# Queries and keys of the next head pair: eight transfers issued together, or twelve smaller ones issued step by step

**Profiler page.** The page is one execution under the profiler, slowest core; times in us unless marked ns, Lnnn a source line. Parts: engine busy times, 40 slices in busy tenths (PEclk is TensorE's granted clock), DMA queues, the critical chain, the costliest instruction groups (busy, mean ns, idle before and its releaser), DMA issues.

```text
span 4157.4 us, 85530 instructions
## 1 busy us (share of the span) xinstructions
PE 3899.3 (94%) x33280; PEld 2599.7 (63%) x33280; DVE 2551.6 (61%) x5117; ACT 2126.7 (51%) x3606; POOL 1310.2 (32%) x1158
## 2 busy tenths in 40 slices
PE   7999999999979999999999999999999999999998
PEld 6888888888745555555555555555555555655554
DVE  5434343434267666676767677776767667676765
ACT  3222222222156556565656566565656566565654
POOL 0000000000034444444444444444444444444443
PEclk9999999999989999999999999999999999999999
DMA  5535353535344434444344434434443444434441
GB/s 207 212 151 213 150 215 148 216 147 218 142 115 103 107 89 101 117 103 105 91 105 104 108 100 112 112 85 108 101 115 89 105 98 117 108 90 112 100 108 46
DMA packets 186714, 517.10 MB, mean 124 GB/s; under 512 B 19200, under 2 KB 19200, under 8 KB 186368
## 3 DMA queue, kind: packets, MB, share of 16 engines
q1 hardware_dynamic: 186368, 512.31, 42.8%
HBM read 310.91 MB, written 201.33 MB: 123 GB/s over the span
## 4 chain that ended last, share of the span: by engine, by line
PE 40%; issue 13%; DVE 12%; ACT 7%; DMA 0%; SPq 0%; DVEq 0%; ACTq 0%
PE s_ps L658 11%; PE t_ps L672 10%; PE o_ps L688 10%; PE y_ps L700 9%; DVE s_ps L597 9%; ACT probs L558 3%; ACT pT L564 3%; DVE low L597 1%; DVE pT L608 1%; ACT oT_hi L572 1%; DVE xy L621 1%; DMA k_hl<-qk_scratch 0%; DVE oT_lo L615 0%; DVEq L60 0%; SPq L477 0%
## 5 line engine op out<-in xcount | busy, mean ns | idle before, releaser
L530 POOL TENSOR_SCALAR probs<-probs,recip 128x1024 f32<-128x1024 f32 x1024 | 1151.0, 1124 | 2810.1 <-DVE recip L603 2810.1
L558 ACT ACTIVATE probs<-s_ps,low 128x1024 f32<-128x1024 f32 x1024 | 1142.7, 1116 | 888.7 <-DVE low L597 830.5
L597 DVE CUSTOM_DVE_ANT_0 s_ps<-s_ps,mask 128x1024 f32<-128x1024 f32 x1024 | 1254.4, 1225 | 114.3 <-PE s_ps L658 114.3
L608 DVE COPY pT<-t_ps 128x512 f32<-128x512 f32 x1024 | 698.3, 682 | 745.2 <-PE t_ps L672 744.9
L672 PEld LDWEIGHTS t_ps<-ident,probs 64*128 64x128 f32 x16384 | 653.8, 140 | 689.3 <-issue 638.5
L688 PE MATMUL o_ps<-pT,v_sb 128*64 128x512 f32 x4096 | 1011.7, 613 | 10.1 <-issue 9.4
L672 PE MATMUL t_ps<-ident,probs 64*128 64x64 f32 x16384 | 722.5, 226 | 168.2 <-ACT pT L564 108.8
L658 PE MATMUL s_ps<-k_hl,q_hh 64*128 64x512 f32 x4096 | 741.6, 432 | 39.7 <-DMA k_hl<-qk_scratch 24.6
L564 ACT COPY pT<-t_ps 128x512 f32<-128x512 f32 x1024 | 594.2, 580 | 237.3 <-PE t_ps L672 234.6
L688 PEld LDWEIGHTS o_ps<-pT,v_sb 128*64 128x64 f32 x4096 | 252.4, 137 | 387.4 <-issue 359.9
L658 PEld LDWEIGHTS s_ps<-k_hl,q_hh 64*128 64x128 f32 x4096 | 341.7, 190 | 149.1 <-ACT probs L558 76.8
(11 more groups left out here) (58 smaller groups left out, 3823.5 us busy)
## 6 DMA issues: line engine op xcount, KB each, us to landing
qk_scratch<-hi_out SPq DMA_DIRECT2D x128, 512.0 KB, 2.6
qk_scratch<-lo_out SPq DMA_DIRECT2D x128, 512.0 KB, 2.6
q_hh<-qk_scratch SPq DMA_DIRECT2D x128, 512.0 KB, 6.4
q_ll<-qk_scratch SPq DMA_DIRECT2D x128, 512.0 KB, 9.7
k_hl<-qk_scratch SPq DMA_DIRECT2D x256, 256.0 KB, 11.6
xs<-in_x SPq DMA_DIRECT2D x16, 2048.0 KB, 9.1
v_scratch<-v_out SPq DMA_DIRECT2D x16, 2048.0 KB, 13.6
v_sb<-v_scratch SPq DMA_DIRECT2D x64, 512.0 KB, 3.4
```

The source lines that it names most:

```text
L530: nc.gpsimd.tensor_scalar(probs[:, j, :], probs[:, j, :], recip[:, j:j + 1], 1.0, ALU.mult, ALU.mult).then_inc(normed, 1)
L558: nc.scalar.activation(probs[:, j, :], s_ps[k % 2][:, :], ACT.Exp, bias=low[:, j:j + 1], scale=-1.0, accum_out=total[:, j:j + 1]).then_inc ...
L597: nc.vector.tensor_tensor_reduce(ps, ps, mask[:, qt, :], 1.0, 3.0e38, ALU.add, ALU.min, low[:, j:j + 1]).then_inc(masked, 1)
L608: nc.vector.tensor_copy(pT[:, half, hd, :, (2 * (qt % 4) + 0) * HD:(2 * (qt % 4) + 1) * HD], t_ps[0][:, :].rearrange("p (t n) -> p t n", t ...
```

**Starting point.**

| | before |
|---|---|
| median of 3 runs | 4158.93 us |
| profiled execution, its own time | 4159.02 us |
| span of the profile | 4157.4 us |
| PE matmul busy | 3899.3 us (94%) |
| DVE busy | 2551.6 us (61%) |
| ACT busy | 2126.7 us (51%) |
| POOL busy | 1310.2 us (32%) |
| mean granted clock of TensorE | 0.988 |
| moved by DMA | 517.10 MB, mean 124 GB/s |

**Task.**

```python
h = jnp.maximum(_layernorm(x, axis=-1), 0.0)
q = (h @ Wq + bq).reshape(b, n, H, HD)      # k and v alike
scores = jnp.einsum('bqhd,bkhd->bhqk', q, k) / jnp.sqrt(jnp.float32(HD))
scores = scores + (1.0 - adj)[None, None, :, :] * -1000000000.0
attn = jax.nn.softmax(scores, axis=-1)
out = jnp.einsum('bhqk,bkhd->bqhd', attn, v).reshape(b, n, d)
return x + out @ Wo + bo
```

**Modification.** The eight transfers of a pair (four of 512 KB, four of 256 KB) become twelve of 256 KB. The part `n` of the next pair is issued in step `n` of the current one, for the steps 0 to 11, in place of all parts at the end of the pair before. The wait for the last scores of the pair before stands ahead of part 0 alone; the other parts have no wait of their own. The bytes are the same. The two pairs that are loaded before the first step are loaded in twelve parts as well.

```diff
+    QK_PARTS = 12
...
-            def load_qk(b, pair):
+            def load_qk(b, pair, n):
+
                 QHI, QLO, KHI, KLO = range(4)
-                top, bottom = slice(0, HD), slice(HD, P)
-                left, right = slice(0, BANK), slice(BANK, N)
-                for dst, rows, i in ((q_hh, top, QHI), (q_hh, bottom, QHI), (q_ll, top, QLO), (q_ll, bottom, QLO)):
-                    sp.dma_start(dst[rows, pair % 2].bitcast(F32),
-                                 qk_d[b, pair, i].rearrange("(h p) n -> p h n", h=2)).then_inc(qk_loaded[pair % 2], 16)
-                for rows, cols, i, keys in ((top, left, KHI, left), (bottom, left, KHI, right), (top, right, KLO, left), (bottom, right, KLO, right)):
-                    sp.dma_start(k_hl[rows, pair % 2, :, cols].bitcast(F32),
-                                 qk_d[b, pair, i, :, keys].rearrange("(h p) n -> p h n", h=2)).then_inc(qk_loaded[pair % 2], 16)
+                par = pair % 2
+                tops = (slice(0, HD), slice(HD, P))
+                if n < 8:
+                    hd, low, rows = n // 4, n // 2 % 2, tops[n % 2]
+                    sp.dma_start((q_hh, q_ll)[low][rows, par, hd].bitcast(F32),
+                                 qk_d[b, pair, (QHI, QLO)[low], hd * HD:(hd + 1) * HD]).then_inc(qk_loaded[par], 16)
+                else:
+                    low, h = (n - 8) // 2, n % 2
+                    sp.dma_start(k_hl[tops[h], par, :, low * BANK:(low + 1) * BANK].bitcast(F32),
+                                 qk_d[b, pair, (KHI, KLO)[low], :, h * BANK:(h + 1) * BANK]
+                                 .rearrange("(h p) n -> p h n", h=2)).then_inc(qk_loaded[par], 16)
...
-                    if k % (2 * UT) == 2 * UT - 1 and not (last and pair >= PAIRS - 2):
-                        wait_apart(sp, scored, b * BT + (k + 1), sp_passed)
-                        load_qk(b + (pair + 2) // PAIRS, (pair + 2) % PAIRS)
+                    n = k % (2 * UT)
+                    if n < QK_PARTS and not (first and pair == 0) and not (last and pair == PAIRS - 1):
+                        if n == 0:
+                            wait_apart(sp, scored, b * BT + k, sp_passed)
+                        load_qk(b + (pair + 1) // PAIRS, (pair + 1) % PAIRS, n)
...
-            load_qk(0, 0)
+            for n in range(QK_PARTS):
+                load_qk(0, 0, n)
             load_v(0, 0)
-            load_qk(0, 1)
+            for n in range(QK_PARTS):
+                load_qk(0, 1, n)
...
-                    pe.wait_ge(qk_loaded[par], b * (128 * PAIRS // 2) + 128 * (k // (4 * UT) + 1))
+                    pe.wait_ge(qk_loaded[par], b * (16 * QK_PARTS * PAIRS // 2) + 16 * QK_PARTS * (k // (4 * UT) + 1))
```

**After the run.** The kernel now needs 1.5% less time.

The changed kernel takes 4098.83 us, the median of 4 runs (4092.43 to 4100.31), against 4159.26 us for the kernel before, the median of 4 runs (4158.02 to 4163.33). The ratio is 0.985, with a 95% interval of 0.9833 to 0.9867: 60.4 us less. The profiled execution took 4099.86 us with a span of 4098.3 us.

What follows compares the result with a forecast made beforehand. PE was taken to bound the second stage. The first pairs' stops, 22.9 us or about 32 us with the clock, would shrink by some 60%, 19 us, other costs staying within 1 or 2 us: 4140 us, range 4108 to 4167.

Steps and rivals of the forecast that it cites:

- what bounds the kernel, and what the loads cost: Second stage: PE is the limit, no pair waits for data; instruction transfers queue among loads, stopping PE 68.7 us.
- the factor for the clock: PE's stops in the second stage: each costs about 1.4 times its length, as the granted clock there is 0.89.
- the place alone: Each batch's first pair: a store delays part 8, the burst shrinks from 3 MB to 2 MB, some 60% goes: 19 us.
- The second pair: Each batch's second pair: everything is spread, but no stop followed a burst there before, as the projection runs beside it.
- the sentence on the third and fourth pair: A batch's third and fourth pair: parts follow at once, so burst, bytes and about the issue time stay; no gain.
- the way to a slower kernel: Remaining bursts: shifted phases or more, smaller transfers raise stops by a half, 32 us against 19 gained; slower: chance 0.13.

**Why the prediction was wrong.**

The prediction was 4140 us, within 4108 to 4167; measured were 4098.83 us. The direction was right, the size a third of what came (19 us forecast, 60.4 measured).

**The main cause of the outcome.** PE stood still for its own next instructions, whose transfer started late while the queries and keys of the next pair were issued and not yet moved. All 36 stops of the kernel before come at one place of a block of 256 instructions, and each ends 1.2 to 1.7 us after a packet of instructions has landed. The change halves the rate at which SP hands over the 2 MB of queries, since an issue took SP 0.6 us for 256 KB as for 512 KB. So less data is outstanding when PE's instructions are wanted: the median time from the issue of a transfer of keys to its landing fell from 11.6 to 7.5 us. PE's idle time for issue fell from 68.7 to 24.8 us, and less of the time after it ran at half the clock. With the twelve transfers issued all at once, where the eight had stood, the kernel took 4105.07 us; with the eight old ones unchanged and SP's issue stretched by three tiny transfers behind each large one it took 4067.56 us, and the idle time for issue was 4.9 us.

**Right: what bounds the kernel, and what the loads cost.** The prediction said that no pair waits for its data, that PE's stops fall into the loads, and that instructions queue among the data there. That held, as far as a trace can show a queue: with the same eight transfers each behind a wait of its own step, so that they do not pile up, the stops sank to 0.8 us and the time to 4066.37 us.

**Right: the factor for the clock.** A stop was priced at 1.4 times its length. Measured: 60.4 us gained for 43.9 us of stops, 1.38. Between the profiled executions of the other kernels and that of before it lies between about 1.2 and 1.5.

**Near in time, partly by luck: the place alone.** The prediction gave 19 us to the first pair of each batch, whose keys wait behind a store: 22.9 us of stops there, of which some 60% should go. The stops there were 22.2 us. With the eight old transfers put into the steps of the change, the kernel gained 15.3 us, and the first pairs 14.1 us of their time; but their stops fell only to 15.3 us, by 31%. In the full change the first pairs gained 25.9 us; with the twelve transfers all at once, which is the split without the place, they gained 21.8 us. The second pair was said to have no stops; it had 1.6 us.

**The step that failed** was the sentence on the third and fourth pair: that there "the burst stays whole, with the same bytes and about the same issue time". The bytes are the same, but not the issue time. It took the issue to go with the bytes. The eight transfers' timeline had two of 512 KB in 1.25 us and four of 256 KB in 2.56 us: 0.6 us each, for the one size as for the other. Four transfers more had to cost 2.5 us more, and did: 7.6 us or more in place of 5.2. That was to be read from the profile before. These two pairs had been given nothing; they gained 30.2 us, half of the whole, and their stops fell from 44.5 to 18.5 us. Splitting alone had been left out of the sum, or was feared as the way to a slower kernel, at 4172 us (above the range's own end of 4167); it was worth 54 us.

**What stays open.** Stretching the issue to 7.7 us with large transfers gave 32 us, and with small ones 54. Some 20 us are left that were not taken apart. The size of a transfer may have a share of its own. But with large transfers SP also runs up to 256 KB ahead at each step of the issue (an estimate: 1.2 us of moving at 213 GB/s), and the tiny transfers were in the queue too. The Trainium skill, page "DMA: Bandwidth & Descriptors", section "Queues, rings and completion order", says that a transfer engine takes turns between its queues, and changes over only when a packet of one is through. That would favour smaller transfers if their packets are smaller too. The packets that the profile counts are not: those of 512 B and more number 167514 before and 167516 after, for the same bytes; whether they are the packets of that rule, no run here shows. By that rule alone the amount outstanding would matter little. Here the same eight transfers, issued more slowly, left 4.9 us of stops in place of 68.7. That an instruction packet starts late was seen; what it waits behind inside the transfer engines was not.

**What to carry to other kernels.**

Look where the stops that a profile puts down to "issue" fall: if they lie within bursts of loads, and a multiple of 256 of PE's instructions apart, the loads cost time though nobody waits for their data. Then hand the data over about as slowly as it moves, behind waits that are there anyway. Parts put into steps of a program are not paced by that: here those without a wait went out 0.6 us apart, and only a wait held SP back. For the burst, count issues as well as bytes: at about 0.6 us an issue for 256 and for 512 KB, the number of transfers sets how fast the queue fills.

**What the runs showed of the hardware that was not expected.**

- An issue of 512 B, of 256 KB and of 512 KB took SP about 0.6 us each when one followed the other; one of 128 KB in 32 rows took 0.46 us, and a lone one 0.33 to 0.35 us.
- PE stopped for instructions at the boundary of every 256th one only, and went on 1.2 to 1.8 us after a packet of 16384 bytes had landed. In the second stage such a packet landed at most 15.7 us before PE came to its block.
- A burst of 3 MB at nearly the same rate need not stop PE for long: with the eight old transfers and three tiny ones behind each large one, the 15 us from the load's begin had a DMA share of 0.88 and 195 GB/s (before: 0.92 and 202), and PE was busy 14.08 us of them at full clock, where it had been 11.28 us at a clock of 0.90:

```profile
1999.10:2014.10 15.00, 14.08 (x160) 8.59 (x159) 11.94 (x26) 10.60 (x20) 6.72 (x6) 1.00 0.88 195
```

- After the 3.5 us in which PE did nothing, the granted clock was 0.51 in the next 3 us.
